# Second attention of a two-layer kernel: each half batch's scores in two visits of two head groups, not one of four

## The chip, the cores and the metric

The kernel runs on one core of one Trainium2 chip. The metric is the device time of a run in microseconds (us). Times of the kernel before are the median of three runs. The engines are TensorE (PE in the profile, its weight loads PEld), VectorE (DVE), ScalarE (ACT), GpSimd (POOL) and SyncE (SP).

## What is computed

Two layers with adaptive layer norm. Each has an attention and a feed-forward part, and each part's result is multiplied by a gate and added to x, which has shape 8 x 256 x 128. The change touches the attention of the second layer (called L1 in the reference): 16 heads of 8 dimensions, a window of 64, where each block of 64 queries sees 128 keys, its own block's and the block's before.

```python
x = L0_attn_x                                    # (8, 256, 128)
h = _layernorm(x) * (1 + ca) + sa
x = x + ga * _L0_attn_ref(h, ...)
h = _layernorm(x) * (1 + cb) + sb
x = x + gb * _L0_ffn_ref(h, ...)                 # 8 experts
h = _layernorm(x) * (1 + ca) + sa
x = x + ga * _L1_attn_ref(h, Wq, Wk, Wv, Wo)     # here
h = _layernorm(x) * (1 + cb) + sb
return x + gb * _L1_ffn_ref(h, ...)              # FP4 quantised

def _block_local_attn(q, k, v, window):          # W = 64, nb = 4 blocks of a batch's 256 rows
    k2 = jnp.concatenate([kp, kb], axis=3)       # previous and own block: 128 keys
    v2 = jnp.concatenate([vp, vb], axis=3)
    base = (j > i) & (j <= i + W)
    mask = base[None, :, :] & prev_ok[:, None, :]
    scores = jnp.einsum('bhnqd,bhnkd->bhnqk', qb, k2) * scale
    scores = jnp.where(mask[None, None], scores, -1e30)
    p = jax.nn.softmax(scores, axis=-1)
    return jnp.einsum('bhnqk,bhnkd->bhnqd', p, v2)
```

## The kernel before

The kernel is five stages one after the other (`setup`, `attention`, `experts`, `attention1`, `quant_ffn`), each a block in which every engine has its own program. Engines wait for each other with semaphores, and each engine works strictly in its program's order. The change is in `attention1` (line 949 on), the second attention.

Its work is a pipeline over the 8 batches. A batch has 256 rows, two halves (t = 0 and 1) of 128 rows each. The 16 heads are four groups (p = 0 to 3) of four heads, and the scores of one group and one half, 128 queries by 4 x 128 keys, fill one PSUM bank, `bankS[p]`. So a batch is 8 units of work, and it has 8 slots, k = 0 to 7: slot k serves half k // 4 and group k % 4. `run` (line 87) writes out batches -1, 0, 1 and, at the end, 6 to 9; batches 2 to 5 are a hardware loop. Batches beyond the first and last hold only the jobs that fill and drain the pipeline.

In slot k the engines do this:

- TensorE, `slot` (line 1241). At k = 0 and 4 it first puts the mask of group 3 into bank 3 (`mask_bank`, line 1199: one bf16 matmul of 128 x 512, with start=True) and then calls `scores` for all four groups (line 1204): 8 tile matmuls in fp32, two for each bank, each with 32 rows of contraction and 64 queries at its own place in the array, added onto the mask. One increment of `s_scores` follows. Then `turn` (line 1216) transposes the probabilities of the unit two slots back, four transposes into the single bank `bankT`. `values` (line 1223), the product with V, comes at k = 2 and 6. The jobs of `JOBS` (line 953) follow: T (transpose the normalised x) and KQ (keys and queries) of the next batch at k = 0 and 1, V of the next batch at k = 5, and LT, CT and Y (the end of the attention of one or two batches back) at k = 4, 1 and 2. At the end of slots 1, 2, 3 the masks of groups 0, 1, 2 are put into the banks for half 1, and at the end of slots 5, 6, 7 those of half 0 of the next batch. A mask waits (`s_shift`) until VectorE has read the bank's last scores.
- VectorE, `softmax_shift` (line 1060): waits for `s_scores`, takes the maximum over the keys out of the bank (line 1065), subtracts it and writes `prob` to SBUF (line 1067, increments `s_shift`). In slot 3 it also has the statistics of batch b + 2 and `gate_y` of batch b - 2, which waits for the Y job; in slot 7 `combine` of batch b - 1 and `ff_stats`.
- ScalarE, `slot` (line 1127): copies the bank of a turn to `pT` (line 1125), then takes the exp of the current unit (line 1139), then evacuates the job of this slot: the T job gives `hT` (line 1109), for which the KQ job waits. Slot 3 has a copy of the bank of `values` to `OL`, for which LT waits.
- GpSimd: spreads the keys of the next batch into `Kz` in slot 2 (line 1016), for which `scores` waits at the first half of a batch (`s_Kz`), normalises x of batch b + 2 in slot 3, adds the gated result to x in slot 5.

No DMA is issued in this stage.

Of the kernel before, what the change touches and what calls it, by code (L numbers as in the profile page):

```python
# [15 lines left out]
B = 8  # L16
# [28 lines left out]
def wait(eng, sem, value):  # L45

    if isinstance(value, int) and value <= 0:
        return
    eng.wait_ge(sem, value)


def settle(eng):

    eng.nop(nofuse=True)
# [27 lines left out]
def has(b, lo, hi):  # L82

    return not isinstance(b, int) or lo <= b < hi


def run(eng, slots, slot, prologue, chains=(), ahead=1, after=2):

    prologue()
    for b in range(-ahead, 2):
        for k in range(slots):
            slot(b, k, b % 2)
    with eng.Fori(1, B // 2 - 1) as it:
        for c in chains:
            c.enter(it, 1, c.per_pair)
        for par in range(2):
            for k in range(slots):  # L100
                slot(2 * it + par, k, par)
    for c in chains:
        c.leave(1, B // 2 - 2)
    for b in range(B - 2, B + after):
        for k in range(slots):
            slot(b, k, b % 2)
# [39 lines left out]
def ff_stats(nc, dve, m, b):  # L146
    stats, mv = m["ff_stats"], m["ff_mv"]
    wait(dve, m["s_ff_rstd"], b)
    for t in range(T):
        last = nc.vector.bn_stats(stats[:, t, :], m["x"][:, T * b + t, :])  # L150
    last.then_inc(m["s_ff_stats"], 1)
    dve.wait_ge(m["s_ff_stats"], b + 1)
    settle(dve)
    for t in range(T):
        last = nc.vector.bn_aggr(mv[:, t, :], stats[:, t, :])
    last.then_inc(m["s_ff_mv"], 1)
# [792 lines left out]
def attention1(nc, m):  # L949
# [5 lines left out]
    with ExitStack() as ctx:  # L955
# [6 lines left out]
        def sem(name):  # L962
            return ctx.enter_context(nc.semaphore(f"b_{name}"))
# [26 lines left out]
        s_scores, s_shift, s_prob, s_tr, s_pT, s_pv, s_OL = [sem(n) for n in [  # L990
            "scores_ready", "shifted", "probs_ready", "probs_transposed", "pT_ready", "pv_done", "O_read"]]
# [53 lines left out]
        @block.vector  # L1045
        def _(dve):
            link = Chain(dve, s_dch)
            link.per_pair = 2 * (NU + 2)

            def stats_of(b):  # L1050
                wait(dve, s_xn, b - 1)
                for t in range(T):
                    last = nc.vector.bn_stats(stats[:, t, :], x[:, T * b + t, :])
                link(last)
                settle(dve)
                for t in range(T):
                    last = nc.vector.bn_aggr(mv[:, t, :], stats[:, t, :])
                last.then_inc(s_mv, 1)

            def softmax_shift(n, b, k):  # L1060
                p = k % 4
                dve.wait_ge(s_scores, 2 * b + k // 4 + 1)
                s3 = bankS[p][:].rearrange("p (h k) -> p h k", h=4)
                mx = nmax[:, p % 2, :]
                link(nc.vector.tensor_reduce(mx, s3, AX, ALU.max))  # L1065
                wait(dve, s_tr, n - 3)
                nc.vector.tensor_tensor(prob[:, p, :].rearrange("p (h k) -> p h k", h=4), s3,  # L1067
                                        mx.unsqueeze(2).to_broadcast([P, 4, KW]), ALU.subtract).then_inc(s_shift, 1)

            def combine(b):  # L1070
                dve.wait_ge(filled["LT"], b + 1)
                o = bank_of["LT"][:].rearrange("p (g e) -> p g e", e=16)
                link(nc.vector.reciprocal(rec[:], o[:, :, 8]))
                wait(dve, filled["CT"], b)
                nc.vector.tensor_tensor(comb[:], o[:, :, 0:8], rec[:].unsqueeze(2).to_broadcast([P, T * H, HD]), ALU.mult)\
                    .then_inc(read["LT"], 1)

            def gate_y(b):
                dve.wait_ge(filled["Y"], b + 1)
                dve.wait_ge(s_x, b + 1)  # L1080
                nc.vector.tensor_tensor(yg[:], bank_of["Y"][:, 0:256].rearrange("p (t c) -> p t c", t=T),
                                        rows[:, 0, b, :].unsqueeze(1).to_broadcast([P, T, C]), ALU.mult).then_inc(read["Y"], 1)

            def slot(b, k, par):
                if has(b, 0, B):
                    softmax_shift(NU * b + k, b, k)
                if k == 3 and has(b, 0, B - 2):
                    stats_of(b + 2)
                if k == 3 and has(b - 2, 0, B):
                    gate_y(b - 2)  # L1090
                if k == 7 and has(b - 1, 0, B):
                    combine(b - 1)
                if k == 7 and has(b - 2, 0, B - 1):
                    dve.wait_ge(s_x, b)
                    ff_stats(nc, dve, m, b - 2)

            def prologue():
                stats_of(1)

            run(dve, NU, slot, prologue, [link])  # L1100
# [53 lines left out]
        def _(pe):  # L1154
# [44 lines left out]
            def mask_bank(b, t, p):  # L1199
                mask = m["maskb"][:, 128 + 128 * t:256 + 128 * t].unsqueeze(1).to_broadcast([P, 4, KW])  # L1200
                wait(pe, s_shift, NU * b + 4 * t - 4 + p + 1)
                nc.tensor.matmul(bankS[p][:], identb[:], mask, start=True, stop=False)

            def scores(b, t, par):

                if t == 0:
                    pe.wait_ge(s_Kz, b + 1)
                for j in range(2):
                    at = P * t + W * j
                    for p in range(4):  # L1210
                        last = nc.tensor.matmul(bankS[p][W * j:W * j + W, :], KQ[par][32 * p:32 * p + 32, 1, at:at + W],  # L1211
                                                Kz[par][32 * p:32 * p + 32, :, at:at + KW], start=False, stop=True,
                                                tile_position=(32 * p, W * j))
                last.then_inc(s_scores, 1)

            def turn(n, r):
                pe.wait_ge(s_prob, n + 1)
                wait(pe, s_pT, n)
                for i in range(4):
                    last = nc.tensor.transpose(bankT[:, P * i:P * i + P], prob[:, r, P * i:P * i + P], ident)  # L1220
                last.then_inc(s_tr, 1)

            def values(b, t, par):

                pe.wait_ge(s_pT, NU * b + 4 * t + 4)
                if t == 0:
                    pe.wait_ge(read["V"], b + 1)
                    wait(pe, s_OL, b)
                for g in range(2):
                    for j in range(2):  # L1230
                        for i in range(2):
                            for c in range(4):
                                h = 8 * g + 2 * c + i
                                at = 16 + ((2 * t + j) * H + h) * VB - 16 * i
                                col = 256 * g + P * t + W * j
                                last = nc.tensor.matmul(bankO[32 * c:32 * c + 32, col:col + W], V_sb[par][:, at:at + VB],
                                                        pT[:, 4 * t + h // 4, P * (h % 4) + W * j:P * (h % 4) + W * j + W],
                                                        start=i == 0, stop=i == 1)
                last.then_inc(s_pv, 1)

            def slot(b, k, par):
                if k % 4 == 0 and has(b, 0, B):
                    mask_bank(b, k // 4, 3)
                    scores(b, k // 4, par)
                if k < 2 and has(b - 1, 0, B):
                    turn(NU * b + k - 2, (k - 2) % 4)
                if k >= 2 and has(b, 0, B):
                    turn(NU * b + k - 2, (k - 2) % 4)
                if k == 2 and has(b - 1, 0, B):
                    values(b - 1, 1, 1 - par)  # L1250
                if k == 6 and has(b, 0, B):
                    values(b, 0, par)
                for i, (at, name, db) in enumerate(JOBS):
                    if at == k and has(b + db, 0, B):
                        bank_free(b, i)
                        job(b + db, name)
                if k % 4 and has(b + k // 4, 0, B):
                    mask_bank(b + k // 4, 1 - k // 4, k % 4 - 1)

            run(pe, NU, slot, lambda: None)  # L1260


# [742 lines left out]
```

## Time and profile before

| | before |
|---|---|
| median of 3 runs | 668.1 us (668.08 to 669.23) |
| the profiled execution's own time | 667.17 us |
| its span, from first to last instruction | 665.4 us |
| mean granted clock of TensorE, share of full speed | 0.955 |
| TensorE / VectorE / ScalarE / GpSimd busy | 577.7 / 407.0 / 349.8 / 192.1 us |

The second attention runs from about 437 us to about 574 us of the span. TensorE's matmuls are pipelined: a group's duration holds the way through the array, so a following group may start before it has ended, and distances between starts tell what an operation takes of the queue. An fp32 matmul stands in the trace as two records. "Idle before" with an arrow names who released the engine.

### The profile page before, as it was taken

How to read it: one execution, taken by the hardware profiler on the slowest of the kernel's cores; microseconds unless marked ns; L12 is line 12 of the kernel's file. 1: busy time of each engine (PE TensorE's matmuls, PEld its weight loads, DVE VectorE, ACT ScalarE, POOL GpSimd, SP SyncE). 2: the span in 40 equal slices, each digit the busy share in tenths (PEclk: the TensorE clock that was granted, in tenths of full speed). 3: DMA queues.
4: the chain of work that ended last, by engine and by line, in shares of the span. 5: the costliest groups of instructions: out<-in, count | busy, mean ns of one | idle time of the engine just before them, and what ended most of it. 6: DMA issues, size and time to landing. Idle time of an engine off the chain costs nothing. (4 is left out here: it accounts for less than half of the span.)

```text
span 665.4 us, 15195 instructions
## 1 busy us (share of the span) xinstructions
PE 577.7 (87%) x5292; PEld 483.2 (73%) x5292; DVE 407.0 (61%) x1122; ACT 349.8 (53%) x732; POOL 192.1 (29%) x439
## 2 busy tenths in 40 slices
PE   4899999999987999999999999778888888457774
PEld 3677877787876999999999999735655665324443
DVE  4467778777884523334334364236788878489984
ACT  1455564556445756656466564427766777333321
POOL 1732454234421010010100101253344421445532
PEclk9999999999996999999999999959999999788887
DMA  5850000000001000000000000000000000000000
GB/s 168 295 168 1 1 1 2 0 0 1 1 1 33 2 1 1 1 1 2 0 0 0 0 2 1 1 0 2 1 2 1 0 1 3 0 2 8 16 17 24
DMA packets 10614, 12.76 MB, mean 19 GB/s; under 512 B 1576, under 2 KB 7744, under 8 KB 10432
## 3 DMA queue, kind: packets, MB, share of 16 engines
q1 hardware_dynamic: 9472, 11.79, 5.5%
q8 instruction: 33, 0.54, 0.3%
q10 hardware_dynamic: 1088, 0.26, 0.2%
q14 instruction: 21, 0.17, 0.1%
HBM read 10.95 MB, written 1.10 MB: 18 GB/s over the span
## 5 line engine op out<-in xcount | busy, mean ns | idle before, releaser
L1524 ACT ACTIVATE e_hid<-e_H,b1T 128x256 f32<-128x256 f32 x256 | 100.2, 475 | 47.5 <-PE e_H L1601 47.2
L1610 PE MATMUL e_Y<-w,e_hid 128*128 128x128 f32 x1024 | 124.6, 275 | 0.0
L1610 PEld LDWEIGHTS e_Y<-w,e_hid 128*128 128x128 f32 x1024 | 119.9, 192 | 0.0
L1456 DVE SCALAR_TENSOR_TENSOR e_acc<-e_Y,e_sel,e_acc 128x128 f32<-128x128 f32 x112 | 34.1, 346 | 105.0 <-PE e_Y L1610 105.0
L1065 DVE TENSOR_REDUCE b_nmax<-b_S 128x4 f32<-128x512 f32 x64 | 43.7, 682 | 28.2 <-PE b_S L1211 27.6
L1220 PEld LDWEIGHTS b_T<-con,b_prob 128*128 128x128 f32 x256 | 29.0, 142 | 30.8 <-issue 14.9
L1125 ACT COPY b_pT<-b_T 128x512 f32<-128x512 f32 x64 | 37.3, 582 | 25.8 <-PE b_T L1220 25.4
L1220 PE MATMUL b_T<-con,b_prob 128*128 128x128 f32 x256 | 40.6, 281 | 10.7 <-ACT b_pT L1125 10.7
L773 ACT ACTIVATE a_prob<-a_prob 128x512 f32<-128x512 f32 x48 | 30.4, 633 | 35.3 <-DVE a_prob L604 35.3
L1139 ACT ACTIVATE b_prob<-b_prob 128x512 f32<-128x512 f32 x64 | 40.5, 634 | 14.2 <-DVE b_prob L1067 14.0
L1067 DVE TENSOR_TENSOR b_prob<-b_S,b_nmax 128x512 f32<-128x512 f32 x64 | 44.2, 691 | 4.7
L768 ACT COPY a_pT<-a_T 128x512 f32<-128x512 f32 x48 | 28.1, 586 | 34.9 <-PE a_T L895 34.8
L1368 POOL TENSOR_SCALAR e_veps<-e_mv 128x2 f32<-128x2 f32 x7 | 1.8, 258 | 144.0 <-DVE e_mv L1407 144.0
L481 POOL COPY a_V<-a_vtok 32x128 f32<-32x128 f32 (+1 forms) x128 | 36.6, 286 | 15.2 <-ACT a_vtok L734 10.2
L1601 PE MATMUL e_H<-e_hT0l,e_w1h 128*128 128x256 f32 x128 | 39.4, 308 | 0.2 <-ACT e_hid L1524 0.2
L1601 PE MATMUL e_H<-e_hT1l,e_w1h 128*128 128x256 f32 x128 | 38.9, 304 | 0.0
L1601 PE MATMUL e_H<-e_hT0h,e_w1h 128*128 128x256 f32 x128 | 36.7, 286 | 0.0
L1601 PE MATMUL e_H<-e_hT0h,e_w1l 128*128 128x256 f32 x128 | 36.7, 286 | 0.0
L884 PE MATMUL a_S<-a_Km,a_Qbd 128*128 128x256 f32 x128 | 36.5, 380 | 0.0
L1601 PE MATMUL e_H<-e_hT1h,e_w1h 128*128 128x256 f32 x128 | 36.2, 282 | 0.0
L1601 PE MATMUL e_H<-e_hT1h,e_w1l 128*128 128x256 f32 x128 | 36.1, 282 | 0.0
L604 DVE TENSOR_TENSOR a_prob<-a_S,a_nmax 128x512 f32<-128x512 f32 x48 | 33.2, 691 | 2.0
(286 smaller groups left out, 1332.8 us busy)
## 6 DMA issues: line engine op xcount, KB each, us to landing
rows<-modulation SPq DMA_DIRECT2D x1, 2048.0 KB, 9.9
w<-in_L_ffn_W SPq DMA_DIRECT2D x1, 2048.0 KB
gates<-modulation SPq DMA_DIRECT2D x2, 512.0 KB, 4.7
out<-x SPq DMA_DIRECT2D x8, 128.0 KB, 1.8
x<-in_L_attn_x SPq DMA_DIRECT2D x1, 896.0 KB, 7.6
wmod<-in_L_wmod SPq DMA_DIRECT2D x2, 384.0 KB, 5.2
con<-constants SPq DMA_DIRECT2D x1, 528.0 KB, 4.1
wraw<-in_L_ffn_w_down SPq DMA_DIRECT2D x1, 176.0 KB, 2.4
```

The costliest lines, as they stand in the source:

```text
L481: last = nc.gpsimd.tensor_copy(V[par][row:row + W, windows[0]::J, :, 9 * r:9 * r + 8], src[:, 0:len(windows), :, r, :])
L604: nc.vector.tensor_tensor(prob[:, slot_of, :].rearrange("p (h k) -> p h k", h=heads), s3, mx.unsqueeze(2).to_broadcast([P, heads, 512 // h ...
L884: last = nc.tensor.matmul(bank[:, 256 * i:256 * i + 256], Qbd[par][:, p, t, :], Km[par][:, T * p + t, :, :].rearrange("p s k -> p (s k)"), ...
L1065: link(nc.vector.tensor_reduce(mx, s3, AX, ALU.max))
L1067: nc.vector.tensor_tensor(prob[:, p, :].rearrange("p (h k) -> p h k", h=4), s3, mx.unsqueeze(2).to_broadcast([P, 4, KW]), ALU.subtract).th ...
L1125: nc.scalar.copy(pT[:, u, :], bankT[:]).then_inc(s_pT, 1)
L1139: nc.scalar.activation(prob[:, k % 4, :], prob[:, k % 4, :], ACT.Exp).then_inc(s_prob, 1)
L1220: last = nc.tensor.transpose(bankT[:, P * i:P * i + P], prob[:, r, P * i:P * i + P], ident)
L1456: last = nc.vector.scalar_tensor_tensor(acc[par][:, t, :], bankY[e % 2][:, C * t:C * t + C], sel[par][:, t, e:e + 1], b2s[:, t, :] if e == ...
L1524: nc.scalar.activation(hid[e % 2][:, c, :], bankH[c][:, 0:T * P], ACT.Gelu_apprx_tanh, bias=m["b1T"][:, HC * e + c:HC * e + c + 1]).then_i ...
L1601: last = nc.tensor.matmul(bankH[c][:, 0:T * P], w1s[pw][:, e, P * c:P * c + P], hTs[par][px][:], start=i == 0, stop=i == 2)
L1610: last = nc.tensor.matmul(bankY[e % 2][:, C * t:C * t + C], hid[e % 2][:, c, P * t:P * t + P], m["w2"][:, HC * e + c, :], start=c == 0, st ...
```

## The change

`scores` gets a further argument, the half of the groups, and makes 4 of the 8 tile matmuls, for groups 0 and 1 or for groups 2 and 3. TensorE's `slot` calls it four times a batch in place of twice. Groups 2 and 3 of half k // 4 stay at slots 0 and 4. Groups 0 and 1 move ahead to slots 2 (half 1 of this batch) and 6 (half 0 of the next batch). The mask of group 1 moves from the end of those slots to their beginning, in front of the visit. VectorE's wait counts four increments of `s_scores` a batch: one for each two slots. The wait for `Kz` comes with the first visit of a batch and so two slots earlier.

```diff
             def softmax_shift(n, b, k):
                 p = k % 4
-                dve.wait_ge(s_scores, 2 * b + k // 4 + 1)
+                dve.wait_ge(s_scores, 4 * b + k // 2 + 1)
                 s3 = bankS[p][:].rearrange("p (h k) -> p h k", h=4)
                 mx = nmax[:, p % 2, :]
                 link(nc.vector.tensor_reduce(mx, s3, AX, ALU.max))
@@
-            def scores(b, t, par):
-
-                if t == 0:
+            def scores(b, t, half, par):
+
+                if t == 0 and half == 0:
                     pe.wait_ge(s_Kz, b + 1)
                 for j in range(2):
                     at = P * t + W * j
-                    for p in range(4):
+                    for p in (2 * half, 2 * half + 1):
                         last = nc.tensor.matmul(bankS[p][W * j:W * j + W, :], KQ[par][32 * p:32 * p + 32, 1, at:at + W],
                                                 Kz[par][32 * p:32 * p + 32, :, at:at + KW], start=False, stop=True,
                                                 tile_position=(32 * p, W * j))
@@
             def slot(b, k, par):
                 if k % 4 == 0 and has(b, 0, B):
                     mask_bank(b, k // 4, 3)
-                    scores(b, k // 4, par)
+                    scores(b, k // 4, 1, par)
+                if k % 4 == 2 and has(b + k // 4, 0, B):
+                    mask_bank(b + k // 4, 1 - k // 4, 1)
+                    scores(b + k // 4, 1 - k // 4, 0, (par + k // 4) % 2)
                 if k < 2 and has(b - 1, 0, B):
                     turn(NU * b + k - 2, (k - 2) % 4)
@@
-                if k % 4 and has(b + k // 4, 0, B):
+                if k % 2 and has(b + k // 4, 0, B):
                     mask_bank(b + k // 4, 1 - k // 4, k % 4 - 1)
```

## Rows read from the trace of the kernel before

**Rows 1.** Busy time of each engine over the span, from the page.

```profile
PE 577.7 (87%) x5292; PEld 483.2 (73%) x5292; DVE 407.0 (61%) x1122; ACT 349.8 (53%) x732; POOL 192.1 (29%) x439
```

**Rows 2.** Waits, 442 to 566: who for whom, us, times, longest.

```profile
DVE b_nmax L1065 <- PE b_S L1211: 27.6, 12, 10.8
...
PE b_J L1177 <- ACT hT L1109: 7.0, 7, 2.2
```

**Rows 3.** Timeline: start, length, engine, line, operation; one visit and its neighbours.

```profile
512.50 0.59 PE L1202 MATMUL b_S<-maskb,identb 128*128 128x512 bf16 x2
513.02 1.11 PE L1211 MATMUL b_S<-b_Kz,b_KQ 32*64 32x512 f32 x16
514.07 0.66 PE L1220 MATMUL b_T<-con,b_prob 128*128 128x128 f32 x4
...
465.32 0.69 PE L1211 MATMUL b_S<-b_Kz,b_KQ 32*64 32x512 f32 x8
```

**Rows 4.** Timeline of TensorE, batch 4: what opens and closes it.

```profile
505.27 0.66 PE L1220 MATMUL b_T<-con,b_prob 128*128 128x128 f32 x4
...
506.77 0.63 PE L1220 MATMUL b_T<-con,b_prob 128*128 128x128 f32 x4 [0.62 <-ACT b_pT L1125]
508.33 1.13 PE L1177 MATMUL b_J<-hT,w1T 128*128 128x256 f32 x4 [0.93 <-ACT hT L1109]
...
519.39 0.38 PE L1202 MATMUL b_S<-maskb,identb 128*128 128x512 bf16 x1
520.04 0.39 PE L1202 MATMUL b_S<-maskb,identb 128*128 128x512 bf16 x1 [0.27 <-DVE b_prob L1067]
...
521.40 0.66 PE L1220 MATMUL b_T<-con,b_prob 128*128 128x128 f32 x4
```

**Rows 5.** Timeline of ScalarE in slot 0 of batch 4.

```profile
506.04 0.58 ACT L1125 COPY b_pT<-b_T 128x512 f32<-128x512 f32 x1 [1.39 <-PE b_T L1220]
507.20 0.63 ACT L1139 ACTIVATE b_prob<-b_prob 128x512 f32<-128x512 f32 x1 [0.57 <-DVE b_prob L1067]
507.73 0.55 ACT L1109 ACTIVATE hT<-b_J,modT 128x256 f32<-128x256 f32 x1
```

**Rows 6.** Timeline of VectorE and GpSimd in batch 4.

```profile
510.26 1.85 POOL L1016 TENSOR_SCALAR b_Kz<-b_KQ,con 128x256 f32<-128x256 f32 x4 [3.02 <-ACT b_KQ L1112]
...
512.23 0.42 DVE L1081 TENSOR_TENSOR b_yg<-b_J,rows 128x256 f32<-128x256 f32 x1 [0.18 <-PE b_J L1196]
514.24 0.69 DVE L1065 TENSOR_REDUCE b_nmax<-b_S 128x4 f32<-128x512 f32 x1 [1.58 <-PE b_S L1211]
...
515.66 0.68 DVE L1065 TENSOR_REDUCE b_nmax<-b_S 128x4 f32<-128x512 f32 x1
```

**Rows 7.** Timeline of TensorE, batch 0 to batch 1, then stretch 443 to 448 (clock third last).

```profile
440.65 2.01 PE L1211 MATMUL b_S<-b_Kz,b_KQ 32*64 32x512 f32 x16 [1.00 <-POOL b_Kz L1016]
442.59 0.69 PE L1173 MATMUL b_J<-con,b_xn 128*128 128x128 f32 x2
445.45 2.05 PE L1177 MATMUL b_J<-hT,w1T 128*128 128x256 f32 x4 [2.17 <-ACT hT L1109]
...
458.56 0.66 PE L1220 MATMUL b_T<-con,b_prob 128*128 128x128 f32 x4
...
443.00:448.00 5.00, 2.83 (x9) 1.84 (x8) 4.86 (x8) 2.18 (x4) 0.00 (x0) 0.50 0.00 0
```

**Rows 8.** Timeline of TensorE: turns of slot 0 of batches 2, 6, 7; batch 7.

```profile
473.34 0.66 PE L1220 MATMUL b_T<-con,b_prob 128*128 128x128 f32 x4
...
537.35 0.66 PE L1220 MATMUL b_T<-con,b_prob 128*128 128x128 f32 x4
...
552.88 0.66 PE L1220 MATMUL b_T<-con,b_prob 128*128 128x128 f32 x4
...
555.76 0.63 PE L1220 MATMUL b_T<-con,b_prob 128*128 128x128 f32 x4 [0.39 <-ACT b_pT L1125]
...
560.12 0.66 PE L1220 MATMUL b_T<-con,b_prob 128*128 128x128 f32 x4
```

## The prediction

> **What bounds the kernel now.** I read the page first: in a span of 665.4 us TensorE (PE) is the busiest engine, with VectorE (DVE) next [rows 1]. That is an average over four stages, and the change touches only the second attention, from about 437 to 574 us, so everything below is read there. The waits by engine come second: in this stage VectorE waited 27.6 us for score banks, of which 10.8 us is the wait before the first one, so 16.8 us of stalls lie inside. TensorE waited 7.0 us in seven waits for the modulated input hT [rows 2]. The reader should see that both engines wait for each other, so neither share tells what a change is worth. The third view is the timeline of TensorE over one batch in the middle, and I take batch 4, which runs from the turn at 505.27 to the turn at 521.40, 16.13 us [rows 4]. (A "turn" is the four transposes of one head group's probabilities, line 1220; a "visit" is one call of `scores`.) Between 508.33 and the visit that starts at 513.02 TensorE never waits, and VectorE waits 1.58 us for that visit [rows 3, 4, 6]. So in the first half of a batch the end is set by TensorE's own queue, after a wait for hT. In the second half it is set by VectorE: the last mask waits for shift 7, 0.65 us after the mask ahead of it instead of 0.21 [rows 4].
>
> **What the change adds.** Each half batch is visited twice, so 16 visits become 32; the matmuls and masks stay the same in number. What does a visit of half the matmuls cost? A full one issues 8 tile matmuls of two passes each, 16 records in 1.11 us [rows 3]. The first 8 records, all the tiles of one pass, lie within 0.69 us, against about 0.64 us for one record: they run side by side, staggered by about 7 ns. A half visit still has two passes one after the other, so it saves only 8 staggers, 8 x 7 ns = 0.05 us. On TensorE's queue a visit takes from the second mask (512.50 + 0.21 = 512.71; two masks take 0.59 us and one 0.38, so they are 0.21 apart) to the next turn at 514.07, 1.36 us. Without it the turn would start 0.22 us after the mask. **A visit costs 1.14 us**, and half of a visit costs nearly the same. In the Trainium skill, "TensorE: Matmul & The Clock Gate", section "Measured speedup vs the span model", tiles run together take one matmul's time plus about 4 ns per further tile. The rows say 7 ns; by 4 ns a half visit would save 0.03 us, and the sum below would be about 0.7 us larger. It is a rule against this change, as two visits of four tiles cost two durations where one of eight cost one. The skill's "TensorEngine Tiling (Array Packing)", section "Key Properties", says that changing the tiling mode drains the engine. The gap of 0.31 us from mask to visit fits that.
>
> **What it takes away.** In the changed order the banks of groups 0 and 1 of the next half are filled two slots ahead of their use, and those of groups 2 and 3 while VectorE works on 0 and 1. VectorE's 16.8 us of stalls on a visit then have no cause of this kind. The question is whether TensorE has the time, so I walk its queue through batch 4, with its turn of slot 0 as zero.
> 1. Slots 0 and 1: turn, T job, turn, KQ job. KQ waits for hT. Before, hT came late because ScalarE's exp of slot 0 waited for shift 0 until 507.20 [rows 5], and KQ started at 3.06 [rows 4]. In the new order shift 0 is done early, since its scores were made in slot 6. What is left is ScalarE's own queue: it copies the turn at 0.77, the exp follows 0.48 later, hT 0.53 after that, and hT takes 0.55, with 0.05 to TensorE: 2.38. The second turn starts at 1.50 [rows 4] and is issued by 1.94, so hT is still last, and KQ moves from 3.06 to about 2.39, a gain of 0.67 us.
> 2. Slots 1 to 4: masks 0 and 1 are then back to back, their shifts long done. One more visit at slot 2: +1.14.
> 3. Slots 6 and 7: one more visit, +1.14. The wait of mask 3 for shift 7 goes (520.04 - 519.39 - 0.21 = 0.44 us) [rows 4].
> 4. Four half visits in place of whole ones: -0.21.
> Sum: 16.13 + 2.28 - 0.67 - 0.44 - 0.21 = **17.1 us per batch, all of it on TensorE's queue**.
> Is VectorE still in time? Slots take 1.41 us each (514.24 to 515.66 [rows 6]). Its multiplication by the gate in slot 3 (`gate_y`, 512.23 [rows 6]) waits for the Y job, which now stands behind the added visit of slot 2: Y ends near 7.4 on this clock, so slots 4 to 7 run from about 7.9 to 13.6. Mask 3 of the next slot 0 asks for shift 7 near 15.9, so the margin is 2.3 us and this new, longer wait costs nothing. Behind `gate_y` only VectorE's slots 4 to 7 are queued. ScalarE's copies of the turns and exps (0.5 us each in its queue) also end ahead of the turns that need them. GpSimd's key spreading, 1.85 us long [rows 6] and started by the KQ evacuation near 4.1, is done by 6.1; its scores, moved two slots forward, ask at 12.6. No DMA is moved in this stage. VectorE's stall is thus not removed but replaced: it runs ahead and then waits for `gate_y` or a later visit.
>
> **Batch by batch.** Batches 2 to 5 took 537.35 - 473.34 = 64.0 us [rows 8]; at 17.1 each they take 68.4: **+4.4**. Batch 6 took 552.88 - 537.35 = 15.5 [rows 8]: **+1.5**. Batch 1 lacks the CT and Y jobs, before and after alike, so the same +1.5. In batch 7 one visit is added (its slot 6 has none) (+1.14), a turn at 555.76 no longer waits 0.39 us [rows 8], because the copy that it waits for is then done earlier than the visit, and three half visits save 0.15: **+0.6** to the turn at 560.12. From there on a ladder of turn and copy at about 1.4 us a step ends the stage in either kernel. The start: the T job now stands behind two masks and the second visit, at the low of the two clock levels (0.50 granted, 1.2 GHz [rows 7]). Two masks at twice 0.21, a short drain and a visit of 1.94 us (442.59 - 440.65) put T at about 445.4 in place of 442.59. hT then follows T at once (T 0.69, hT 0.55, hand-overs), so KQ starts near 446.8 in place of 445.45. From KQ to the turn of 458.56 come two added visits, +2.08, less about 0.6 for a mask and a turn that now fall behind the rise of the clock. Together **+2.8**. Bounds: +1, if the busier engine gets its clock back sooner (the mask, the KQ job and the visit at the low level hold some 2 us that would halve), and +5, if all of KQ and the visit behind it run at the low level.
> Total: 2.8 + 1.5 + 4.4 + 1.5 + 0.6 = **+10.8 us**. The profiled execution took 667.2 us (span 665.4 and 1.8 around it) and would take 678.0; it lies 0.9 under the median of 668.1, so the median would be 678.9. I round down to **678.5**, since some of the many small hand-overs may be shorter once TensorE never starves.
>
> **Rivals.**
> A. Half a visit costs half. A pass holds the queue for 1.11 - 0.64 = 0.47 us, 0.42 without the staggers. If the 8 tiles were limited by what they stream together, 4 would need 0.21, twice per visit. The 32 visits then cost 32 x 0.42 = 13.4 us less than I count: 10.8 - 13.4 = -2.6, 665.5 us. Against it: the first record of a visit lasts as long as the last, 0.64 us, and all 8 start together, so no tile waits for another. 4%.
> B. VectorE is the bound, the end on the other side. Then the 16.8 us of stalls leave the path, less about 1 us at the edges: 652 us. It decides for itself if TensorE's work and waits fit in VectorE's batch of about 14.3 us (eight slots of 1.41, 1.3 for slot 3's extras, 1.7 for slot 7's). I count 17.1, so this needs 2.8 us of my TensorE waits to be absent; a partial case lies between 655 and 667. 4%.
> C. The added visits just fill time that TensorE wasted. Its waits in this stage are 7.0 us for hT and those for pT copies (0.62 in the turn at 506.77); if the visits filled them, the sum would be near zero, 666.8 to 669.4. Against it: the copy waits (turn, short job, turn) have no visit between them in either order. 3%.
> D. The cost is less than counted but real, 669.5 to 673.5: the start gives back most, or drains hide. 5%.
> E. The clock. Before, it was at 0.50 until past 448 [rows 7]. If it stays there longer, or falls again in the stage, each us of TensorE's work costs two: 682.5 to 688. 8%.
> My forecast, 673.5 to 682.5, has 76%. Its own range takes in the bounds of the start (-1.8, +2.2) and about 0.3 us a batch either way. The stated range, 672 to 684, reaches into D and E for some 6% more, so that about 18% lies outside. About 0.2% is what a measurement of this kernel can tell from no change: faster 8%, same 3%, slower 89%.
>
> **What would show it.** In the profile after, line 1211 should have the same 256 matmuls, with visits of 8 records lasting about 1.06 us. VectorE's wait for score banks should be small and its wait for Y under `gate_y` several us a batch. The distance between turns of slot 0 should be 17 us, KQ should start about 2.4 us behind its turn, and the masks should wait for no shift. If the batch is 16.1 or less, either the visit is cheaper (A) or TensorE's queue was not the path (B); the length of a visit tells which. If most of the loss stands before the clock's rise, the start is what I got wrong.

## The result, and the profile after

The changed kernel takes 681.3 us (680.9 to 681.4, four runs) against 668.7 us before (668.1 to 669.6, four runs). The ratio is 1.0186, with a 95% interval of 1.0169 to 1.0204: **slower by 12.6 us**. The prediction was 678.5 us, 672 to 684. The profiled execution's own time is 681.29 us and its span 679.5 us.

The page after, busy time, answers to [rows 1]:

```profile
PE 597.0 (88%) x5292; PEld 486.6 (72%) x5292; DVE 406.7 (60%) x1122; ACT 349.0 (51%) x732; POOL 192.6 (28%) x439
```

The same 5292 matmuls keep TensorE busy 19 us longer. The group of the score matmuls, before and then after (line, engine, operation, count | busy, mean ns | idle before):

```profile
L1211 PE MATMUL b_S<-b_Kz,b_KQ 32*64 32x512 f32 x256 | 18.7, 642 | 1.0 <-POOL b_Kz L1016 1.0
```

```profile
L1211 PE MATMUL b_S<-b_Kz,b_KQ 32*64 32x512 f32 x256 | 36.0, 632 | 1.9 <-POOL b_Kz L1016 1.9
```

It is still 256 records, each about as long as before, but they now cover 36.0 us where they covered 18.7. The waits from 442 to 577 us, in the second attention of the changed kernel, answer to [rows 2] (who for whom: us, times, longest):

```profile
DVE b_yg L1081 <- PE b_J L1196: 20.6, 6, 4.2
DVE b_nmax L1065 <- PE b_S L1211: 18.4, 9, 9.8
...
PE b_J L1177 <- ACT hT L1109: 2.5, 7, 0.7
```

VectorE's stalls on score banks fell from 16.8 us to 8.6 (18.4 less the first wait of 9.8), and TensorE's wait for hT from 7.0 to 2.5. In their place VectorE now waits 20.6 us under `gate_y` for the Y job, and 26.6 us to the end of the stage at 587.5, which this stretch cuts off; before it was 6.2 us in the whole stage. So its waiting did not go away; it moved to another job of the same queue. The timeline of TensorE over batch 3 of the changed kernel answers to [rows 3, 4]:

```profile
495.74 0.66 PE L1220 MATMUL b_T<-con,b_prob 128*128 128x128 f32 x4
496.23 0.38 PE L1173 MATMUL b_J<-con,b_xn 128*128 128x128 f32 x2
497.24 0.63 PE L1220 MATMUL b_T<-con,b_prob 128*128 128x128 f32 x4 [0.63 <-ACT b_pT L1125]
498.14 1.13 PE L1177 MATMUL b_J<-hT,w1T 128*128 128x256 f32 x4 [0.27 <-ACT hT L1109]
...
499.32 0.60 PE L1202 MATMUL b_S<-maskb,identb 128*128 128x512 bf16 x2
499.85 1.09 PE L1211 MATMUL b_S<-b_Kz,b_KQ 32*64 32x512 f32 x8
500.87 0.66 PE L1220 MATMUL b_T<-con,b_prob 128*128 128x128 f32 x4
501.45 1.10 PE L1236 MATMUL b_O<-b_pT,b_V 128*32 128x64 f32 x64
502.48 0.71 PE L1196 MATMUL b_J<-w1T,b_combT 128*128 128x128 f32 x4
503.03 0.60 PE L1220 MATMUL b_T<-con,b_prob 128*128 128x128 f32 x4
503.47 0.60 PE L1202 MATMUL b_S<-maskb,identb 128*128 128x512 bf16 x2
503.99 1.09 PE L1211 MATMUL b_S<-b_Kz,b_KQ 32*64 32x512 f32 x8
...
506.43 0.63 PE L1220 MATMUL b_T<-con,b_prob 128*128 128x128 f32 x4 [0.33 <-ACT b_pT L1125]
...
511.44 0.59 PE L1202 MATMUL b_S<-maskb,identb 128*128 128x512 bf16 x2
511.97 1.09 PE L1211 MATMUL b_S<-b_Kz,b_KQ 32*64 32x512 f32 x8
512.99 0.66 PE L1220 MATMUL b_T<-con,b_prob 128*128 128x128 f32 x4
```

A visit of 8 records lasts 1.09 us, where 16 records lasted 1.11. From turn of slot 0 to turn of slot 0 the batch takes 512.99 - 495.74 = 17.25 us. No mask waits for a shift, and KQ starts 2.40 us behind its turn. VectorE in the same batch, answering to [rows 6]:

```profile
503.35 0.42 DVE L1081 TENSOR_TENSOR b_yg<-b_J,rows 128x256 f32<-128x256 f32 x1 [3.39 <-PE b_J L1196]
503.69 0.68 DVE L1065 TENSOR_REDUCE b_nmax<-b_S 128x4 f32<-128x512 f32 x1
```

The scores that it needs next are there from the visit of 499.85, but VectorE stands 3.39 us in front of `gate_y` and the next shift comes behind it. The turns of slot 0 of batches 1, 2, 6 and 7, and the turn of slot 4 of batch 7, answer to [rows 7, 8]:

```profile
461.97 0.66 PE L1220 MATMUL b_T<-con,b_prob 128*128 128x128 f32 x4
...
478.49 0.66 PE L1220 MATMUL b_T<-con,b_prob 128*128 128x128 f32 x4
...
547.47 0.66 PE L1220 MATMUL b_T<-con,b_prob 128*128 128x128 f32 x4
...
564.70 0.66 PE L1220 MATMUL b_T<-con,b_prob 128*128 128x128 f32 x4
...
572.49 0.66 PE L1220 MATMUL b_T<-con,b_prob 128*128 128x128 f32 x4
```

Where the loss lies, with the stage's first record at 431.97 us after and at 431.11 before ("from about 437", as the prediction has it, is later than that):

| stretch | before, us | after, us | difference | predicted |
|---|---|---|---|---|
| start of the stage to the turn of slot 0 of batch 1 | 27.45 | 30.00 | +2.6 | +2.8 |
| batch 1 | 14.79 | 16.52 | +1.7 | +1.5 |
| batches 2 to 5 | 64.0 | 69.0 | +5.0 | +4.4 |
| batch 6 | 15.54 | 17.23 | +1.7 | +1.5 |
| batch 7 to the turn of slot 4 | 7.23 | 7.79 | +0.6 | +0.6 |
| the rest of the stage | 15.1 | 15.1 | -0.1 | 0 |
| the stage | 144.1 | 155.6 | **+11.5** | **+10.8** |

The two profiles differ by 14.1 us, 2.6 more than the stage: 0.9 lies ahead of it and 1.8 in the last stage. How much of that belongs to the change is the question of the experiment with 1 us of idleness. The medians differ by 12.6.

### The profile page after: what moved, and what is told of

Same layout as the page of the kernel before. It is cut to its first block and busy times, and to the rows that moved or that the text cites. A ratio compares the mean times of both kernels' runs of the same rounds, so it can differ in the third digit from the quotient of the medians.

```text
span 679.5 us, 15201 instructions
## 1 busy us (share of the span) xinstructions
PE 597.0 (88%) x5292; PEld 486.6 (72%) x5292; DVE 406.7 (60%) x1122; ACT 349.0 (51%) x732; POOL 192.6 (28%) x439
## 5 line engine op out<-in xcount | busy, mean ns | idle before, releaser
L1459 DVE SCALAR_TENSOR_TENSOR e_acc<-e_Y,e_sel,e_acc 128x128 f32<-128x128 f32 x112 | 34.1, 347 | 105.0 <-PE e_Y L1613 104.9
L1220 PEld LDWEIGHTS b_T<-con,b_prob 128*128 128x128 f32 x256 | 27.1, 140 | 39.9 <-issue 24.1
L1065 DVE TENSOR_REDUCE b_nmax<-b_S 128x4 f32<-128x512 f32 x64 | 43.7, 682 | 18.8 <-PE b_S L1211 18.4
L1211 PE MATMUL b_S<-b_Kz,b_KQ 32*64 32x512 f32 x256 | 36.0, 632 | 1.9 <-POOL b_Kz L1016 1.9
```

The source lines that it names most:

```text
L1459: last = nc.vector.scalar_tensor_tensor(acc[par][:, t, :], bankY[e % 2][:, C * t:C * t + C], sel[par][:, t, e:e + 1], b2s[:, t, :] if e == ...
```

## Experiments

The theory at this point: TensorE's queue is the path in the changed kernel, and each added visit of half the tiles costs about what a whole one costs. The rivals: a visit costs by its tiles, or VectorE is the bound.

### Doubling alone: the two half visits back to back

The edit, against the changed kernel (cut at the dots):

```diff
                 if k % 4 == 0 and has(b, 0, B):
                     mask_bank(b, k // 4, 3)
+                    scores(b, k // 4, 0, par)
                     scores(b, k // 4, 1, par)
-                if k % 4 == 2 and has(b + k // 4, 0, B):
-                    mask_bank(b + k // 4, 1 - k // 4, 1)
-                    scores(b + k // 4, 1 - k // 4, 0, (par + k // 4) % 2)
...
-                if k % 2 and has(b + k // 4, 0, B):
+                if k % 4 and has(b + k // 4, 0, B):
```

> Both half visits of a half batch stand back to back at slots 0 and 4, where the whole visit stood before; the masks are where they were before. So this is the doubling alone, without moving any visit ahead. Theory Q (TensorE's queue is the path and a half visit costs nearly what a whole one does): the second visit follows without a mask between and costs two passes, about 0.9 us, twice a batch. In the half of the batch that VectorE bounds part of it is covered (0.44 us of waiting for shift 7), and in the other hT's chain takes up most of the first one. About +0.6 us a batch, 672 to 675 us. Theory N (a visit costs by its tile matmuls): the same as before, 668.7 us. Theory V (VectorE is the bound): its first scores come no later, so the same as before, 668.7 us.

Measured: 667.5 us, ratio 0.9992 (0.9961 to 1.0023). My theory missed here: 32 visits, and not slower at all. TensorE's timeline of this kernel, the turns of slot 0 on both sides of batch 4 and between them one pair of visits:

```profile
504.92 0.66 PE L1220 MATMUL b_T<-con,b_prob 128*128 128x128 f32 x4
...
519.94 1.11 PE L1211 MATMUL b_S<-b_Kz,b_KQ 32*64 32x512 f32 x16
...
520.99 0.66 PE L1220 MATMUL b_T<-con,b_prob 128*128 128x128 f32 x4
```

Both visits together are one group of 16 records and 1.11 us, exactly the whole visit of [rows 3]. The second one's tiles stand at other rows of the array (`tile_position` in `scores`), and in the trace they start beside the first one's, 7 ns apart, so the pair costs what one visit did. The batch takes 16.07 us (before: 16.13). This means that the number of visits alone costs nothing. If the theory is to stand, the cost must come from what stands between them.

### The same, with a mask between the two

The edit, against the kernel with the pairs:

```diff
                 if k % 4 == 0 and has(b, 0, B):
-                    mask_bank(b, k // 4, 3)
                     scores(b, k // 4, 0, par)
+                    mask_bank(b, k // 4, 3)
                     scores(b, k // 4, 1, par)
```

> As in the pairs kernel, both half visits stand at slots 0 and 4, but the mask of group 3 now stands between them: visit of groups 0 and 1, mask 3, visit of groups 2 and 3. The only difference from the pairs is that the two visits no longer touch. Theory S (what costs is that tiles of two visits cannot run side by side when anything stands between them, 0.85 us of passes and the drains around them): +1.1 us on TensorE's queue per half batch. In the second half of a batch, where VectorE had set the time, TensorE takes over, and the first visit starts without waiting for shift 3 or 7, which gives some of it back: +0.3 to +0.8 us a batch in the loop, 671 to 675 us. Rival (it is the number of visits or of semaphore increments, or the moved order, and not their distance): as the pairs, or faster by the earlier first visit, 664 to 668 us.

Measured: 681.2 us, ratio 1.0167 (1.0137 to 1.0197): 13.7 us above the median of the pairs, for moving one mask by four matmuls. (The two kernels ran beside different runs of the kernel before; by their ratios to it, the distance is about 12 us.) The timeline of TensorE, one pair with the mask between, and two turns of slot 0:

```profile
512.74 0.66 PE L1220 MATMUL b_T<-con,b_prob 128*128 128x128 f32 x4
...
519.61 1.09 PE L1211 MATMUL b_S<-b_Kz,b_KQ 32*64 32x512 f32 x8
520.63 0.39 PE L1202 MATMUL b_S<-maskb,identb 128*128 128x512 bf16 x1
520.95 1.09 PE L1211 MATMUL b_S<-b_Kz,b_KQ 32*64 32x512 f32 x8
...
529.86 0.66 PE L1220 MATMUL b_T<-con,b_prob 128*128 128x128 f32 x4
```

Now the pair takes 520.95 + 1.09 - 519.61 = 2.43 us and the batch 17.12 us, nearly that of the change, although no visit was moved ahead to another slot. The direction and the cause were as theory S said, the size was not: over batches 2 to 5 a batch takes 17.16 us on average against 15.89 with the pairs, +1.3 in place of 0.3 to 0.8. VectorE now waits for scores in all 16 half batches, 34.1 us in sum, where it waited 12 times before, 27.6 us: TensorE has become the path in both halves of a batch. So the price is the separation. A visit that stands alone takes 0.32 us of the queue from the mask's start to its own and 1.02 us, in which its two passes run one after the other, to what follows. Without it, what follows would start about 0.22 us behind the mask, so it costs 1.1 us. Only a mask, a matmul over the full array, was put between; whether something else would part the visits too, and how much of the 1.1 us is the change between tiles and the full array, was not tested.

### Only one half of the batch split

Half 0 alone (slot 6 of the batch before, and slot 0). The edit is shown against the changed kernel and cut; `scores` takes the groups themselves, and VectorE's wait counts three increments a batch:

```diff
                 if k % 4 == 0 and has(b, 0, B):
                     mask_bank(b, k // 4, 3)
-                    scores(b, k // 4, 1, par)
-                if k % 4 == 2 and has(b + k // 4, 0, B):
-                    mask_bank(b + k // 4, 1 - k // 4, 1)
-                    scores(b + k // 4, 1 - k // 4, 0, (par + k // 4) % 2)
+                    scores(b, k // 4, (2, 3) if k == 0 else (0, 1, 2, 3), par)
+                if k == 6 and has(b + 1, 0, B):
+                    mask_bank(b + 1, 0, 1)
+                    scores(b + 1, 0, (0, 1), (par + 1) % 2)
```

> Only half 0 is split: its groups 0 and 1 are visited at slot 6 of the batch before, its groups 2 and 3 at slot 0; half 1 has one whole visit at slot 4. Theory Q: one added visit a batch (+1.14, less 0.1 for two half ones), against it hT comes earlier (-0.67) and mask 3 no longer waits for shift 7 (-0.44): about 0 in the loop, +0.4 in batches 1 and 6, +2 to +2.5 at the start, 671 to 672.5 us. Theory V: half of the stalls go, 660 to 664 us. Theory N: also 660 to 665 us.

Measured: 674.2 us, ratio 1.0085 (1.0068 to 1.0102); a batch in the loop takes 16.27 us. It is slower, as only theory Q allows, but 1.7 us above its range: 0.3 us a batch in place of 0, and the last part of the stage, behind the turn of slot 0 of batch 7, took 1.2 us longer than before. There the granted clock was at 0.50 from 574.0 to 577.3 us, with the last product with V taking 1.9 us of the queue where it takes 1.0; so most of it came with this execution's clock, though only this one profile tells it.

Half 1 alone (slots 2 and 4), the mirror image (added lines alone):

```diff
+                    scores(b, k // 4, (2, 3) if k == 4 else (0, 1, 2, 3), par)
+                if k == 2 and has(b, 0, B):
+                    mask_bank(b, 1, 1)
+                    scores(b, 1, (0, 1), par)
```

> Only half 1 is split: groups 0 and 1 at slot 2, groups 2 and 3 at slot 4; half 0 has one whole visit at slot 0. Theory Q: hT's chain stays as long as before (3.06 us), since shift 0 still follows the visit of slot 0, so an added visit costs 1.14 less 0.1, less the 0.44 of waiting for shift 7: about +0.6 a batch in the loop, +0.9 in batches 1 and 6, +0.6 in batch 7, +1 at the start, 673.5 to 676 us. Theory V: VectorE's wait of 1.6 us at slot 4 goes, about 660 us. Theory N: 660 to 665 us.

Measured: 680.3 us (677.8 to 682.6), ratio 1.0171 (1.0135 to 1.0207). In the loop it is as expected, 16.5 to 16.6 us a batch, +0.6. The total is above the expectation, and the profile shows where: from the start of the stage to the turn of slot 0 of batch 1 it took 33.4 us, in place of 27.5 before. Three stretches of this kernel's trace (busy time of PE, PEld, DVE, ACT, POOL, then the granted clock third last):

```profile
434.30:448.80 14.50, 10.37 (x40) 5.01 (x38) 5.04 (x8) 3.31 (x6) 6.61 (x14) 0.50 0.00 1
448.80:461.60 12.80, 11.27 (x45) 5.83 (x45) 6.18 (x13) 4.81 (x10) 4.39 (x10) 0.50 0.00 0
461.60:475.00 13.40, 12.05 (x204) 7.11 (x203) 8.92 (x17) 8.60 (x16) 4.40 (x10) 1.00 0.01 2
```

The granted clock stayed at 0.50 (1.2 GHz) until 461.6 us, where in the kernel before it rose at about 449. The four executions lie in two pairs 4.6 us apart, and the profile is one of the longer pair. So up to 5 of the 6 us at the stage's start probably belong to the clock, and not to the split. The shorter pair, at 678 us, is still 2 us above the expected range, and no trace here shows it, so that part stays open. Between them the two kernels show that both halves lose, and that the half whose hT wait is shortened (half 0) loses less.

### A faster VectorE, before and after

The maximum is taken over half of the keys, so line 1065 takes about 0.41 us in place of 0.68:

```diff
-                link(nc.vector.tensor_reduce(mx, s3, AX, ALU.max))
+                link(nc.vector.tensor_reduce(mx, s3[:, :, 64:128], AX, ALU.max))
```

> The kernel before, with the maximum taken over the unit's own 64 keys only (half of what line 1065 reads), so VectorE's slot falls from 1.41 to about 1.1 us; the maximum is then that of a part of the keys, everything else is computed as before. Theory Q: before, VectorE sets the second half of each batch until TensorE's queue takes over, about 0.5 us, and slot 0 in the chain to hT, 0.3 us: -0.8 us a batch, 662 to 664 us. Theory V: eight slots of 0.3 us, 2.4 us a batch, 650 us.

Measured: 664.8 us, ratio 0.9912 (0.9879 to 0.9944); a batch takes 15.13 us (from the turn at 504.13 to the turn at 519.26 in its trace), 0.8 below the loop's 15.94 to 16.13. (The median is 0.8 above the expected range.) KQ starts 2.61 us behind the turn in place of 3.06 [rows 4], so about half of the gain comes through shift 0 and hT, and the rest through the later shifts.

> The changed kernel with the same shorter maximum (the unit's own 64 keys only; everything else is computed as before). Theory Q: VectorE is ahead of TensorE all the time in the changed kernel, so a faster VectorE changes nothing in the loop: each batch stays at 17.24 us and the time at 680 to 682 us; only the first batch may give up to 1 us. Theory V: 2.4 us a batch, 663 us.

Measured: 681.8 us, ratio 1.0185 (1.0135 to 1.0234). The timelines of the changed kernel with this edit, TensorE's two turns of slot 0 and then VectorE:

```profile
496.79 0.66 PE L1220 MATMUL b_T<-con,b_prob 128*128 128x128 f32 x4
...
514.04 0.66 PE L1220 MATMUL b_T<-con,b_prob 128*128 128x128 f32 x4
...
504.40 0.42 DVE L1081 TENSOR_TENSOR b_yg<-b_J,rows 128x256 f32<-128x256 f32 x1 [3.94 <-PE b_J L1196]
504.75 0.41 DVE L1065 TENSOR_REDUCE b_nmax<-b_S 128x4 f32<-128x256 f32 x1
```

The batch is 17.25 us, as without the edit, and VectorE's saving turns up as a longer wait under `gate_y`, 3.94 us in place of 3.39. This rules out that VectorE bounds the changed kernel: what helps the kernel before by 0.8 us a batch helps the changed one by nothing.

### What TensorE waits for: hT ahead of the exp

```diff
             def slot(b, k, par):
+                if k == 0 and has(b + 1, 0, B):
+                    evacuate(b + 1, (par + 1) % 2, "T")
                 if has(b, 0, B):
                     act.wait_ge(s_shift, NU * b + k + 1)
                     nc.scalar.activation(prob[:, k % 4, :], prob[:, k % 4, :], ACT.Exp).then_inc(s_prob, 1)
...
-                    if at == k and has(b + db, 0, B) and name not in ("LT", "Y"):
+                    if at == k and has(b + db, 0, B) and name not in ("LT", "Y", "T"):
```

> The kernel before, with one change: in slot 0 ScalarE evacuates the T job to hT before it takes the exp of the unit, not after. Theory Q: KQ then follows the second turn at once, at about 1.95 us behind the first turn in place of 3.06 (2.86 in batches 1 and 6), and the visit of slot 4, for which VectorE waits 1.6 us, comes earlier by the same: -1.1 us in each of batches 2 to 5, -0.9 in 1 and 6, about -1.3 in batch 0, 660.5 to 663 us. Rival V: VectorE sets the batch, and what it does not wait for at slot 4 it waits for at gate_y or at slot 0: 667.5 to 669 us.

Measured on the kernel before: 663.0 us, ratio 0.9913 (0.9887 to 0.9940), and in a second set of rounds 661.5 us, ratio 0.9881 (0.9847 to 0.9916). TensorE in slot 0 of a batch in the loop:

```profile
488.09 0.66 PE L1222 MATMUL b_T<-con,b_prob 128*128 128x128 f32 x4
...
489.60 0.63 PE L1222 MATMUL b_T<-con,b_prob 128*128 128x128 f32 x4 [0.63 <-ACT b_pT L1125]
490.08 1.13 PE L1179 MATMUL b_J<-hT,w1T 128*128 128x256 f32 x4
```

KQ starts 1.99 us behind the first turn, without a wait, where [rows 4] has 3.06, and the batch falls to 14.95 us. So the wait for hT was worth 1.0 us a batch to the kernel before. It can be taken away without splitting anything.

> The changed kernel, with ScalarE's evacuation of the T job to hT moved in front of the exp of slot 0. Theory Q: in the changed kernel the wait for hT is the last wait on TensorE's path that is longer than a copy's; KQ moves from 2.40 us behind the first turn to 1.95, so -0.45 us in each of batches 1 to 6 (17.24 to 16.8 us) and nothing else: 677.5 to 679.5 us. Rival (other waits take its place, such as the exp that is now later): 680.5 to 682 us.

Measured on the changed kernel: 679.9 us, ratio 1.0161 (1.0121 to 1.0202). The batch is 16.73 us, 0.5 less, as expected. The median is 0.4 above the expected range. In its profile the start of the stage took 31.3 us in place of 30.0, with both of the first visits at the low clock level (1.98 us each), which would account for it.

### Both

The pairs with the edit on hT, which I expected to be the fastest:

> The pairs kernel (both half visits back to back at slots 0 and 4) with hT evacuated first. Theory Q: the two gains are in different places and add up: batches of 14.95 - 0.13 = 14.8 us, about 1 us below the kernel with hT first alone, 660.5 to 663 us. Rival: VectorE's floor of about 14.3 us a batch and its hand-overs already bound the hT-first kernel, no gain from the pairs: 662.5 to 664 us.

> The kernel before with hT evacuated before the exp of slot 0, again, beside the pairs with the same edit, so that the two can be compared on one chip in the same rounds. Expected 661 to 664 us, and 0.5 to 1.5 us above the pairs with it.

Measured in the same rounds: 660.6 us, ratio 0.9869 (0.9833 to 0.9905), with batches of 14.88 us, and 661.5 us with batches of 14.95 us without the pairs. The pairs add 0.07 us a batch, half of what I expected, and the intervals overlap, so that no gain from them is shown. The pairs with this edit are 8.5 us faster than the kernel before in the same rounds, and 20.6 us below the changed kernel's median.

### The last stage

```diff
             run(pool, NU, slot, prologue, [link])
+            for _ in range(3):
+                link(nc.gpsimd.memset(xn[:], 0.0))
```

> The kernel before, with three chained fills of an unused buffer on GpSimd at the end of the second attention, about 1 us in which every other engine is idle. It asks whether the last stage, whose span was 1.8 us longer in the changed kernel's profile than in the one before, takes its length from the moment at which it starts. Theory C (the granted clock's low stretches fall elsewhere when the stage starts elsewhere, and the length varies between 89.8 and 92 us from execution to execution): the last stage is 91 to 92 us here, the median 669 to 671 us. Rival (the stage is longer because of what the change leaves behind): the stage stays at 89.8 us and the median rises by 1.0, to 669.7 us, with every execution within 0.5 us.

Measured: 670.0 us (668.4 to 672.2), ratio 1.0000 (0.9977 to 1.0022). The last stage took 89.8 us in its profile, in which it began at 577.5 us in place of 575.5. So this later start did not lengthen it, and theory C missed as far as this one profile can tell; in the changed kernel the stage begins 12 us later, which this run does not test. Nor did the executions lie within 0.5 us, as the rival had it. The stretch of the last stage, in the kernel before and then in the changed one:

```profile
575.50:665.40 89.90, 53.59 (x233) 36.72 (x233) 71.02 (x149) 23.33 (x51) 39.46 (x44) 0.82 0.04 12
```

```profile
587.80:679.50 91.70, 56.13 (x233) 38.69 (x233) 70.63 (x149) 23.34 (x51) 39.54 (x44) 0.76 0.04 12
```

The same 233 matmuls were granted 0.82 of the clock in one and 0.76 in the other. The pairs kernel, whose time is about that of the kernel before, has 91.7 us and 0.76 there too, though its last stage begins 0.8 us earlier, and the profiles of the other kernels lie between 89.8 and 92.1 us. So the 1.8 us is a difference between executions at least as much as one between the kernels. What decides where the clock's low stretches fall stays open, and with it the last 1 us between the stage's +11.5 and the medians' +12.6.

## Why the prediction was right, and where not

- **What bounds the kernel before** held. TensorE's queue with its hT wait set the first half of a batch and VectorE the second: earlier hT gave 1.0 us, a faster VectorE 0.8 us, about half of it through hT. (The kernel has five stages, where the prediction says four; nothing hangs on it.)
- **A visit costs 1.14 us** held for the order of the change: mask to visit 0.31, visit to turn 1.02, less 0.22, is 1.11 us for half a visit. But the reason was told too broadly. I wrote that half a visit costs nearly the same, and expected the pairs to pay for it too. They pay nothing. A visit costs its two passes only if something like a mask stands between it and the next one. That the sum came out near is owed to the order of the change, in which every half visit stands alone.
- **What a half visit saves** was the one row that I misread, with 8 staggers of 7 ns where the trace shows 1.09 against 1.11 us. The second pass inherits the first one's stagger, so only 4 count, 0.03 us. I took off 0.21 us a batch in step 4; it was 0.1. The prediction's 0.03 us from the 4 ns a tile of the Trainium skill ("TensorE: Matmul & The Clock Gate", section "Measured speedup vs the span model") meets this figure by luck. The tiles here start 7 ns apart, and that estimate counted eight staggers as I did; with four it would give 0.016 us.
- **The batch, 17.1 us**, was 17.25. Apart from the stagger, the rest are small hand-overs, where I had counted each job as it stood in the order before. The two turns ahead of `values` now stand behind a visit, and from each to `values` it takes 0.58 us (500.87 to 501.45), where it took 0.53. My rounding down from 678.9 to 678.5 for shorter hand-overs went the wrong way.
- **hT, 2.39 us** behind the turn: 2.40. **The masks' wait for shift 7** goes: no mask waits.
- **VectorE ahead, held by `gate_y`**: 3.39 us in front of it, and a shorter maximum makes that 3.94 and nothing faster. "Score waits small" was too strong: 8.6 us remain, all of them in batches 0 and 1 and slot 0 of batch 2, before the first Y job holds VectorE back.
- **The start, +2.8**: +2.6, by two errors of opposite sign. In the changed kernel's profile the first visit ran at the high clock level, 1.09 us at 441.51 against 2.01 us in [rows 7]. KQ therefore started 14.45 us into the stage, 0.1 later than before, where I had 1.35. From KQ to the turn of batch 1 it took 15.55 us against 13.11, +2.4, where I had +1.5, as the clock was low again until nearly 450.
- **The time, 678.5**, was 681.3. Of the 2.8 us between them 0.7 lies in the sum for the stage, 0.4 is the rounding down, 0.6 is the median before (668.7, where I had 668.1), and 1.1 lies outside the stage and stays open.
- **Rivals.** A (half the tiles, half the cost) fell by the 1.09 us. B (VectorE the bound) fell by the shorter maximum. C (the visits fill idle time) fell in the loop, where TensorE has three waits left in a batch, of 0.63, 0.27 and 0.33 us, and still takes 17.25 us. D (a smaller cost, 669.5 to 673.5) fell with the time: the start gave next to nothing back. E (the clock) was not needed for the median, but it is the likely cause of the 5 us between the executions of half 1's kernel.

## What to carry to other kernels

Here tile matmuls at different places of the array cost one duration as long as they stood next to each other in the queue, and two as soon as a single full-array matmul stood between them. Before splitting such a group for an earlier start, count how often the split stands alone. A stall of one engine is worth removing only if the engine that it waits for has the time: here VectorE's stalls were a symptom of TensorE's queue, and the next job of that queue took them over. The better lever was a short operation on a third engine (hT, 0.55 us) for which the full queue waited, and which stood behind an operation that was itself waiting (the exp, for VectorE).

## What the runs showed of the hardware that I had not expected

- Two calls with a semaphore increment between them do not separate tile matmuls: 4 + 4 tiles ran in 1.11 us as the 8 had. One bf16 matmul of 128 x 512 between them made 2.43 us of it, the matmul included.
- At the start of the same stage the granted clock was at 0.50 for 17 us (kernel before), for two stretches of about 7 us with 1.00 between them (changed kernel), or for 27 us (half 1's kernel), and with it the time probably moved by up to 5 us.
- With the clock's stretches, a last stage of unchanged code varied from 89.8 to 92.1 us between the profiles.
